# Attention with transposed scores in blocks of 256 queries, unrolled, the shift by the maximum on Pool

### Which function is being tuned?

```
x = x + attn(layernorm(x))
x = x + moe(layernorm(x))

attn:  Q, K, V = x @ Wq.T, x @ Wk.T, x @ Wv.T
       scores = Q K^T / sqrt(256), causal mask
       out = softmax(scores) @ V @ Wo.T
moe:   top 2 of softmax(x @ Wg), weights normalised to sum 1
       y_e = relu(x @ W1[e] + b1[e]) @ W2[e] + b2[e]
       out = sum of the two chosen y_e by weight
```

### Which lines change?

The attention and its routing are written anew; the expert stage changes only in the layout of its weights in SBUF. Scores are computed with keys on partitions, in units of 256 queries by 256 keys (136 units: a block b of 256 queries has b + 1). Each unit's scores are copied by ScalarE to a slot of a ring in SBUF, VectorE keeps an elementwise maximum over the units of a block, and at the block's end two transposes, a reduction and two more transposes give a tile in which every partition holds each query's maximum. Pool subtracts it from every slot, ScalarE takes Exp in place and copies the high part, VectorE makes the low part, and the result is used as it lies as the stationary operand of the product with the values. The sum of the probabilities comes from a column of ones beside the values. The transposed x is written straight into place instead of through DMA. The routing handles two tiles at a time. Everything up to the experts is unrolled into numbered steps; the product of a unit comes five steps or more after its scores.

```diff
-QB = 512
-NB = S // QB
...
+LEAD, SUB_AHEAD, EXP_AHEAD, LOW_AHEAD = 5, 3, 2, 1
+BASE_SLOTS, LATE_SLOTS, LATE_FROM = 17, 4, 78
+EARLY_X = 8
...
+UNITS = [(b, i) for b in range(NP2) for i in range(b + 1)]
+NU = len(UNITS)
+def product_steps():
+    steps = []
+    for u, (b, i) in enumerate(UNITS):
+        steps.append(max(last(b) + LEAD, steps[-1] + 1 if steps else 0))
+    return steps
+PV_STEP = product_steps()
...
-            def transpose_probs(n, blocks):
-                pe.wait_ge(probs_ready, n + 1)
-                for b in range(blocks):
-                    ins = nc.tensor.transpose(ps_pt[:, b // 2, (b % 2) * P:(b % 2 + 1) * P],
-                                              probs[:, b * P:(b + 1) * P], ident[:])
...
+            def scores(u):
+                b, i = UNITS[u]
+                if i == 0:
+                    pe.wait_ge(q_done, b + 1)
+                if u >= 2:
+                    pe.wait_ge(scores_saved, u - 1)
+                for a in range(2):
+                    kt = 2 * b + a if i == 0 else 2 * (i - 1) + a
+                    keys = slice(kt * P, (kt + 1) * P)
+                    q0 = P if i == 0 and a == 1 else 0
+                    ins = three(ps_s[:, u % 2, a * 2 * P:(a + 1) * 2 * P - q0],
+                                [((xt_hi[:, c, keys], xt_lo[:, c, keys]),
+                                  (q_hi[:, b % 2, c, q0:2 * P], q_lo[:, b % 2, c, q0:2 * P])) for c in range(DC)])
+                ins.then_inc(scores_ps, 1)
+            def transpose_max(b):
+                pe.wait_ge(block_max_done, b + 1)
+                if b > 0:
+                    pe.wait_ge(max_all_done, b)
+                for j in range(2):
+                    ins = nc.tensor.transpose(ps_m[:, j * P:(j + 1) * P], block_max[:, j * P:(j + 1) * P], ident[:])
+                ins.then_inc(max_t_ps, 1)
+            def spread_max(b):
+                pe.wait_ge(q_max_done, b + 1)
+                for j in range(2):
+                    ins = nc.tensor.transpose(ps_m[:, (2 + j) * P:(3 + j) * P],
+                                              q_max[:, j:j + 1].to_broadcast([P, P]), ident[:])
+                ins.then_inc(max_all_ps, 1)
+            def weigh_values(u):
+                b, i = UNITS[u]
+                if i == 0:
+                    pe.wait_ge(v_done, b + 1)
+                    pe.wait_ge(x1_done, 2 * b)
+                pe.wait_ge(p_done, u + 1)
+                for j in range(2):
+                    if i == 0:
+                        parts = [(2 * b, 0)] if j == 0 else [(2 * b, P), (2 * b + 1, 2 * P)]
+                    else:
+                        parts = [(2 * (i - 1) + a, a * 2 * P + j * P) for a in range(2)]
+                    for n, (kt, col) in enumerate(parts):
+                        hi, lo = p_hi[:, u % 2, col:col + P], ring_lo[:, SLOT[u], col:col + P]
+                        end = i == b and n == len(parts) - 1
+                        nc.tensor.matmul(ps_o[:, j], hi, v_hi[:, kt], start=i == 0 and n == 0, stop=False,
+                                         skip_group_check=True)
+                        nc.tensor.matmul(ps_o[:, j, 0:D], hi, v_lo[:, kt], start=False, stop=False,
+                                         skip_group_check=True)
+                        ins = nc.tensor.matmul(ps_o[:, j], lo, v_hi[:, kt], start=False, stop=end,
+                                               skip_group_check=True)
+                ins.then_inc(pv_done, 1)
...
+            for s in range(END):
+                for p in at_step(V_STEP, s):
+                    values(p)
+                for p in at_step(Q_STEP, s):
+                    queries(p)
+                for p in at_step(T_STEP, s):
+                    take(x_bank, (xt_done, p + 1))
+                    transpose_x(p, ps_x)
+                for b in at_step(X_STEP, s):
+                    transpose_x2(b)
+                for b in at_step(R_STEP, s):
+                    rank(b)
+                for b in at_step(L_STEP, s):
+                    logits(b)
+                if s < NU:
+                    scores(s)
+                for b in range(NP2):
+                    if s == last(b) + 1:
+                        transpose_max(b)
+                    if s == last(b) + 2:
+                        spread_max(b)
+                if s in PV_AT:
+                    weigh_values(PV_AT[s])
...
+            def save_scores(u):
+                act.wait_ge(scores_ps, u + 1)
+                if HELD[u] is not None:
+                    act.wait_ge(pv_done, HELD[u] + 1)
+                copy(slot(u), ps_s[:, u % 2, 0:width(u)]).then_inc(scores_saved, 1)
+            def save_max(b):
+                act.wait_ge(max_all_ps, b + 1)
+                if b >= 2:
+                    act.wait_ge(shifted, last(b - 2) + 1)
+                copy(max_all[:, b % 2], ps_m[:, 2 * P:4 * P]).then_inc(max_all_done, 1)
+            def exps(u):
+                act.wait_ge(shifted, u + 1)
+                nc.scalar.activation(slot(u), slot(u), ACT.Exp, scale=SCALE).then_inc(exp_done, 1)
+            def p_high(u):
+                act.wait_ge(exp_done, u + 1)
+                if u >= 2:
+                    act.wait_ge(pv_done, u - 1)
+                copy(p_hi[:, u % 2, 0:width(u)], slot(u)).then_inc(p_hi_done, 1)
...
+            def running_max(u):
+                b, i = UNITS[u]
+                dve.wait_ge(scores_saved, u + 1)
+                quarters = lambda n: slot(u)[:, n * P:n * P + 2 * P]
+                if i == 0:
+                    ends = ring[:, SLOT[u]].rearrange("p (k n) -> p k n", n=2 * P)[:, :, 0:P]
+                    V.tensor_tensor(ends, ends, causal[:, None, :].to_broadcast([P, 2, P]), ALU.add
+                                    ).then_inc(masked, 1)
+                    dve.wait_ge(masked, b + 1)
+                    if b > 0:
+                        dve.wait_ge(max_chain, u)
+                        apart(dve)
+                    ins = V.tensor_tensor(to3(block_max[:] if b == 0 else diag_max[:], P),
+                                          to3(slot(u)[:, 0:2 * P], P), ends, ALU.max)
+                else:
+                    dve.wait_ge(max_chain, u)
+                    so_far = diag_max[:, None, :].to_broadcast([P, 2, 2 * P]) if i == 1 else pair_max[:]
+                    ins = V.tensor_tensor(pair_max[:], to3(slot(u), 2 * P), so_far, ALU.max)
+                ins.then_inc(max_chain, 1)
+                if i == b:
+                    dve.wait_ge(max_chain, u + 1)
+                    if b == 0:
+                        dve.sem_inc(block_max_done, 1)
+                    else:
+                        dve.wait_ge(max_t_ps, b)
+                        apart(dve)
+                        V.tensor_tensor(block_max[:], pair_max[:, 0], pair_max[:, 1], ALU.max).then_inc(block_max_done, 1)
+            def max_of_queries(b):
+                dve.wait_ge(max_t_ps, b + 1)
+                V.tensor_reduce(q_max[:], to3(ps_m[:, 0:2 * P], P), AX.X, ALU.max).then_inc(q_max_done, 1)
+            def p_low(u):
+                dve.wait_ge(p_hi_done, u + 1)
+                low(ring_lo[:, SLOT[u], 0:width(u)], slot(u), p_hi[:, u % 2, 0:width(u)]).then_inc(p_done, 1)
...
+            def shift(u):
+                b, i = UNITS[u]
+                pool.wait_ge(max_chain, u + 1)
+                if i == 0:
+                    pool.wait_ge(max_all_done, b + 1)
+                    pool.wait_ge(block_max_done, b + 1)
+                    apart(pool)
+                    m = max_all[:, b % 2]
+                    G.tensor_tensor(slot(u)[:, 0:2 * P], slot(u)[:, 0:2 * P], m, ALU.subtract)
+                    ins = G.tensor_tensor(slot(u)[:, 2 * P:3 * P], slot(u)[:, 2 * P:3 * P], m[:, P:2 * P],
+                                          ALU.subtract)
+                else:
+                    m = max_all[:, b % 2:b % 2 + 1, :].to_broadcast([P, 2, 2 * P])
+                    ins = G.tensor_tensor(to3(slot(u), 2 * P), to3(slot(u), 2 * P), m, ALU.subtract)
+                ins.then_inc(shifted, 1)
...
+            for s in range(END):
+                for b in at_step(OUT_STEP, s):
+                    x1_scale(b)
+                for b in at_step(R_STEP, s):
+                    prepare_rows(b)
+                for b in at_step(L_STEP, s):
+                    one_hots(b)
+                u = unit_ahead(s, SUB_AHEAD)
+                if u is not None:
+                    shift(u)
+                for b in at_step(R_STEP, s):
+                    scatter(b)
+                for p in at_step(T_STEP, s):
+                    if p + 2 < NP2:
+                        x_scale(p + 2)
...
```

More of the change, by code:

```diff
@@ L110, in moe_block @@
[L110 to L122, removed]
@@ L136, in moe_block @@
[L136 to L140, removed]
+        with ExitStack() as under:
+            sb("x_skip", [P, NT // 2, VW], F32, under)
+            x_early = sb("x_early", [P, NT // 2, VW], F32, under)
+        v_hi = A("v_hi", [P, NT, VW], F32R)
```

(221 more changed lines are left out.)

1000 lines of the change are left out of this document (323 added, 677 removed).

### Where does the old version spend its time?

The page is one execution under the profiler, slowest core; times in us unless marked ns, Lnnn a source line. Parts: engine busy times, 40 slices in busy tenths (PEclk is TensorE's granted clock), DMA queues, the critical chain, the costliest instruction groups (busy, mean ns, idle before and its releaser), DMA issues.

```text
span 865.9 us, 23026 instructions
## 1 busy us (share of the span) xinstructions
PE 794.1 (92%) x5439; PEld 716.9 (83%) x5440; DVE 539.3 (62%) x1761; ACT 352.7 (41%) x905; POOL 287.7 (33%) x554
## 2 busy tenths in 40 slices
PE   4788999999999999999999999861999999999995
PEld 3677889899899989999999999750788998899895
DVE  3466666775765666566645555477766666666663
ACT  2233333444444444444444444562333334333342
POOL 4114442432322322122112222065244444444344
PEclk9899999999999999999999999995999999999998
DMA  5222321211110111101101100493244444454443
GB/s 165 80 74 74 98 67 55 98 61 61 49 51 28 62 53 49 36 31 42 37 24 30 68 25 19 155 373 112 47 81 78 73 73 75 79 78 68 79 78 40
DMA packets 55440, 63.35 MB, mean 73 GB/s; under 512 B 5872, under 2 KB 50672, under 8 KB 55024
## 3 DMA queue, kind: packets, MB, share of 16 engines
q1 hardware_dynamic: 40720, 43.04, 16.1%
q0 software_dynamic: 13568, 18.90, 12.5%
q10 hardware_dynamic: 1120, 1.06, 0.4%
HBM read 30.43 MB, written 24.15 MB: 63 GB/s over the span
## 4 chain that ended last, share of the span: by engine, by line
PE 84%; issue 4%; DVE 4%; POOL 3%; DMA 2%; ACT 2%; POOLq 0%; SPq 0%; DVEq 0%; ACTq 0%
PE ps L397 68%; PE ps L471 7%; PE ps L649 4%; PE ps L625 2%; PE ps L508 1%; PE ps L426 1%; PE ps L500 1%; DMA xt_lo<-xs_lo 1%; DVE pt_lo L884 1%; ACT pt_hi L730 1%; POOL xg_rows L1399 1%; POOL hot L1371 1%; ACT probs L722 1%; DMA s_sb<-in_L_attn_Wk 1%; POOL rstd L1355 1%
## 5 line engine op out<-in xcount | busy, mean ns | idle before, releaser
L1443 POOL DMA_INDIRECT out<-y_sb,xf x71 | 110.7, 1560 | 151.4 <-ACT y_sb L854 118.7
L397 PE MATMUL ps<-v_hi,pt_hi 128*128 (+1 forms) x528 | 151.5, 287 | 8.4 <-DVE pt_lo L884 7.7
L884 DVE TENSOR_TENSOR pt_lo<-ps,pt_hi 128x256 fp32r<-128x256 f32 (+1 forms) x272 | 101.3, 412 | 91.5 <-ACT pt_hi L730 89.9
L397 PE MATMUL ps<-v_hi,pt_lo 128*128 (+1 forms) x528 | 149.3, 283 | 0.0
L397 PE MATMUL ps<-v_lo,pt_hi 128*128 (+1 forms) x528 | 149.0, 282 | 0.0
L730 ACT CAST pt_hi<-ps 128x256 fp32r<-128x256 f32 (+1 forms) x144 | 52.9, 367 | 196.2 <-PE ps L471 196.2
L947 DVE TENSOR_SCALAR_CACHE_REDUCE s_sb<-ps,run_max 128x512 f32 (+1 forms) x112 | 84.1, 751 | 66.6 <-PE ps L397 66.3
L397 PE MATMUL ps<-xt_hi,q_hi 128*128 (+4 forms) x288 | 121.3, 421 | 0.4 <-DVE q_lo L884 0.3
L397 PEld LDWEIGHTS ps<-v_hi,pt_hi 128*128 128x128 f32 x528 | 100.4, 190 | 19.4 <-issue 10.2
L397 PE MATMUL ps<-xt_hi,q_lo 128*128 (+4 forms) x288 | 110.3, 383 | 0.0
L397 PE MATMUL ps<-xt_lo,q_hi 128*128 (+4 forms) x288 | 110.0, 382 | 0.0
(11 more groups left out here) (166 smaller groups left out, 1766.4 us busy)
## 6 DMA issues: line engine op xcount, KB each, us to landing
xf<-xg_rows SPq DMA_DIRECT2D x71, 130.0 KB, 2.2
w_lo<-in_L_ffn_W SPq DMA_DIRECT2D x16, 512.0 KB, 9.1
x_res<-in_L_attn_in_features SPq DMA_DIRECT2D x32, 128.0 KB, 2.1
xt_hi<-xs_hi SPq DMA_DIRECT2D x16, 256.0 KB, 2.6
xt_lo<-xs_lo SPq DMA_DIRECT2D x16, 256.0 KB, 2.5
out<-x SPq DMA_DIRECT2D x32, 128.0 KB, 1.7
x_in<-in_L_attn_in_features SPq DMA_DIRECT2D x14, 256.0 KB, 2.9
b_sb<-in_L_ffn_b SPq DMA_DIRECT2D x3, 1024.0 KB, 13.2
```

The lines of the kernel that those rows point to most:

```text
L397: ins = nc.tensor.matmul(dst, a, b, start=start and k == 0, stop=stop and k == n - 1, skip_group_check=not check)
L884: return V.tensor_tensor(dst, src, high.bitcast(F32), ALU.subtract)
L1443: G.indirect_dma_start(out=out, out_offset=bass.IndirectOffsetOnAxis(ap=xf[:, u, C_TOK:C_TOK + 1].bitcast(U32), axis=0), in_=y_sb[:, u], i ...
```

### How fast was the old version?

| what | value |
|---|---|
| median of three | 868.1 us |
| the profiled execution: time, span | 867.63 us, 865.9 us |
| mean granted TensorE clock | 0.971 |
| busy in the span: TensorE, its weight loads, VectorE, ScalarE, Pool | 794.1, 716.9, 539.3, 352.7, 287.7 us |
| TensorE busy, 0 to 40 us | 23.58 us |
| 40 to 140 us | 87.47 us |
| 140 to 540 us | 398.09 us |
| 540 to 560 us | 18.10 us |
| 560 to 600 us | 16.04 us |
| 600 to 860 us | 250.78 us |

### What was predicted before the run?

The prediction took TensorE to set the pace in attention, with the expert stage unchanged. From 868 us it took 58 for transposes, added 7 for spreading the maximum and took 5 for the end: 812 us, range 782 to 848.

### Did it help?

The kernel now needs 0.79% more time.

The changed kernel takes 873.6 us (872.99 to 874.66 in five runs) against 866.7 us for the kernel before, measured beside it: a ratio of 1.0079, interval 1.0057 to 1.0101. It is slower by about 7 us, where a gain of 56 us was forecast.

What follows compares the result with a forecast made beforehand.

Steps and rivals of the forecast that it cites:

- TensorE's share: Attention: 24 matmuls of about 256 columns per 256-by-256 unit take 2.81 us at the old pace, bounded at 3.3 us.
- the old chunk: Attention before the change: 128 queries by 512 keys, 18 matmuls in 2.81 us, then 0.44 us of transposes.
- the transposes of the probabilities leave its path: Attention on TensorE: 132 chunks' worth of tiles at 0.44 us each save 58 us.
- spreading the maximum: Attention on TensorE: transposes that spread the maximum put back 64 x 0.11 = 7 us.
- the other engines must keep up with 2.81 us: Attention, per unit: ScalarE's three passes take 2.2 us at most; Pool shifts beside routing; VectorE makes two passes.
- The mechanism of the rival: Attention: Pool's shift, waiting for VectorE, cancels the gain, with routing behind it about 885 us; chance of slower 0.06.
- threshold: Pool's shift over 3.4 us a unit ends slower: 132 x (3.4 - 2.81) = 78 us cancel the gain.
- the hindrance between Pool and VectorE: Attention: both read two SBUF operands and may hinder each other, as Pool's cast did (641 against 184 ns).
- waits in short blocks: Short attention blocks: mutual hindrance of Pool and VectorE expected to cost some 10 us there, about offset elsewhere.
- other savings: Shorter start without stores of transposed x, and two tiles routed at once at the end, about offset some 10 us.
- the end stream better: Last query tile, which waited for VectorE between its groups, should stream better, for some 5 us.

### Why was the prediction wrong?

**The cause.** The shift by the maximum on Pool cost 44 us: the changed kernel takes 873.6 us, and 829.5 us both with Pool's shift cut from 512 to 16 columns a unit and with the whole shift moved to VectorE. The kernel before takes 867 to 868 us. Without Pool's shift the change is a gain of 38 us; with it, a loss of 7. Of the 44 us, 36 are waits of TensorE, and 7 are busy time of TensorE, at a granted clock of 0.95 instead of 0.96.

**What was right: TensorE's share.** The prediction said that a unit of 256 by 256 takes TensorE about as long as the matmuls of the old chunk (2.81 us), and that the transposes of the probabilities leave its path: 58 us less, 7 us more for spreading the maximum. A unit took 2.86 us, and TensorE's busy time in the attention part fell from 523.4 to 477.1 us, by 46.3, and to 469.9 us, by 53.5, with the narrow shift, against the 51 forecast.

**The step that failed: "the other engines must keep up with 2.81 us".** It compared each engine's work per unit with TensorE's, put no time on Pool's shift, and took an engine below that mark to be harmless. Pool's shift took 1.43 us on average, half of the mark, and Pool was busy for 366 us of the 548 us; still TensorE's idle time in the attention part rose from 22.9 to 71.4 us and ate the whole gain. A unit goes from ScalarE to VectorE, to Pool, to ScalarE twice, to VectorE and then to TensorE, and Pool handles it in the order of a queue that also holds the routing. The schedule places the shift three steps ahead of the unit's product. At 2.86 us a step that is 8.6 us, and the four passes from the shift on take 1.28 + 0.63 + 0.62 + 0.69 = 3.2 us where nothing disturbs them: by this estimate 5.4 us are left for waits. They were not always enough: a block's four scatters alone kept Pool from the next shift for 6 us, the shifts then came in a row, and TensorE waited 4.75 us. In all, TensorE waited 35.5 us for the low part of the probabilities, and 15.5 us when the shift was narrow; and it waited 15.0 us for rows of the routing, against 5.5 us. So what stood behind the shift in the queues was held up too. A longer lead was not tried.

**The mechanism of the rival.** The prediction named Pool as the risk, by the right mechanism but with a threshold: the time would be lost only if the shift with its waits took over 3.4 us a unit. That threshold came from the same count of work per unit. The loss came at 1.43 us. The sum itself was not right either: 812 + 78 makes 890 us, not 885, and a gain of 56 us is used up at 2.81 + 56 / 132 = 3.23 us a unit already.

**Time or competition.** The prediction priced the hindrance between Pool and VectorE and waits in short blocks together at some 10 us, offset by other savings. VectorE's two passes did grow from 0.69 to 0.92 us beside Pool's shift. But when Pool, instead of the shift, filled a row with zeros for about as long (1.54 us a unit with the narrow shift, VectorE's passes back at 0.69 us), the kernel took 860.9 us: 31 us above the 829.5 us of the narrow shift alone. So Pool's time alone is enough for 31 us. Competition was not measured by itself: with the shift on VectorE and two-operand work on Pool that no unit waits for, the kernel took 869.3 us, 40 us more than without that work, but it also held up Pool's routing. 31 and 40 us are together more than the 44 us lost, so the two are not shares that add up, and how the 44 us divide between them stays open.

**Not the order alone.** With the shift first in each of Pool's steps, the scatters one a step and the gate's exponential last on ScalarE, the kernel took 869.2 us, 4.4 us less. The exponentials then waited 21.1 us for Pool instead of 79.9, but TensorE still waited 38.8 us for the low part of the probabilities, which VectorE makes: its passes took over 1.0 us on average there, and single ones up to 6.0 us. How Pool's cost divides between the length of a single shift and the work queued around it stays open.

**The rest of the gap.** With the narrow shift the kernel takes 829.5 us, not the 812 forecast, though TensorE's busy time fell as expected. TensorE still waits 35.1 us in the attention part there, 12 us more than before, and its granted clock is 0.96 in the stretch, against 0.99. Nor did the end stream better, for which the prediction took off 5 us. In the last block the products have no scores beside them. Between the last two residual sums, which end the last two blocks, 48.1 us pass in the changed kernel with TensorE busy for 30.6 us, at a granted clock of 0.82; 39.9 us with the narrow shift (busy 30.2) and 33.7 us with the shift on VectorE (busy 28.0). So Pool's shift made this block longer too, and 6 to 10 us of waits are left in it without it. No run isolated that part.

The trace agrees with the Trainium skill, "GPSIMD Engine Reference", section "Specifications", which says that Pool's SBUF interfaces are shared with VectorE and that instructions of VectorE with two SBUF inputs contend: 0.69 us became 0.92 us. The Trainium skill, "GPSIMD Engine Reference", section "Elementwise — side-by-side cycle accounting", has a two-input addition of 2048 columns 1.96 times slower on Pool than on VectorE; here 512 columns took 1.28 us on Pool where nothing stood beside it, against 0.69 us on VectorE, 1.86 times.

### What carries over to other kernels?

When work moves to an idle engine, count not only its time per unit against the bottleneck but the whole round trip of a unit, with everything that stands in that engine's queue, against the lead that the schedule gives it. An engine that is free for a third of the time can still hold up the bottleneck. Here a third pass on the busier VectorE (2.06 us a unit in all) was better by 44 us than the same pass on Pool.

### What had not been expected of the hardware

Sixteen register moves in Pool's queue ahead of each narrow shift (16 columns) took no time that the trace shows: three such shifts in a row lasted 0.57 us with them and without. The trace does not list the moves themselves. And the two engines slow each other in single steps much more than on average; the timeline of VectorE in the changed kernel:

```profile
396.12 1.79 DVE L888 TENSOR_TENSOR pair_max<-ring,pair_max 128x512 f32<-128x512 f32 x1
...
399.54 0.68 DVE L888 TENSOR_TENSOR pair_max<-ring,pair_max 128x512 f32<-128x512 f32 x1
```

The pass that takes 0.68 us by itself took 1.79 us while Pool's shifts ran, that is, about 1.1 us more, nearly the 1.28 us of a whole shift of Pool. It can be far worse where shifts stand back to back. In the kernel with the shift first in each of Pool's steps, VectorE and Pool:

```profile
317.54 6.00 DVE L845 TENSOR_TENSOR ring_lo<-ring,p_hi 128x512 fp32r<-128x512 f32 x1
...
316.74 6.25 POOL L1255 TENSOR_TENSOR ring<-ring,max_all 128x512 f32<-128x512 f32 x5
```

Pool's five shifts took 1.25 us each, as if alone, and VectorE's single pass, begun during the first of them, ended 0.55 us after the last. In the changed kernel one pass took 4.09 us in the same way, ahead of TensorE's longest wait, 8.4 us.
